# Turning y: a sum on VectorE and block transposes in place of a two-diagonal matmul

**Profiler page.** One profiled execution on the slowest core, in us unless ns is written; L12 is line 12 of the kernel. 1 busy time (PEld: TensorE's weight loads), 2 busy tenths in 40 slices (PEclk: granted clock), 3 DMA queues, 4 the chain that ended last, 5 costly groups with the idle time before them and its releaser, 6 DMA issues.

```text
span 2228.7 us, 36133 instructions
## 1 busy us (share of the span) xinstructions
PE 2099.2 (94%) x11458; PEld 1796.1 (81%) x11458; DVE 1444.0 (65%) x1738; ACT 1040.3 (47%) x1373; POOL 387.3 (17%) x211
## 2 busy tenths in 40 slices
PE   9998999999998899999998999999999999679996
PEld 7887787787898788778788988778889987458996
DVE  3665778876455577886656667887655566645454
ACT  3343555654344365554424545555433345653333
POOL 2453033441000013334000002334200000000000
PEclk8999999999999999999998999999999999989998
DMA  4222655542563755653266475555237376864733
GB/s 150 76 75 77 236 180 192 196 161 85 174 185 124 254 195 197 209 191 118 88 205 193 164 246 198 199 198 180 95 117 218 120 220 232 286 214 126 222 130 104
DMA packets 227861, 380.61 MB, mean 171 GB/s; under 512 B 82148, under 2 KB 147684, under 8 KB 225636
## 3 DMA queue, kind: packets, MB, share of 16 engines
q1 hardware_dynamic: 226532, 369.99, 51.4%
q0 software_dynamic: 1152, 8.39, 1.0%
HBM read 344.77 MB, written 33.55 MB: 170 GB/s over the span
## 4 chain that ended last, share of the span: by engine, by line
PE 58%; DVE 13%; issue 8%; ACT 8%; DMA 5%; POOL 4%; SPq 2%; DVEq 0%; ACTq 0%; POOLq 0%
PE banks L662 17%; PE banks L663 17%; PE banks L664 17%; DVE w_lo_t L1307 6%; DMA raw<-in_adapter_w 3%; ACT w_hi_t L1044 3%; POOL scratch L614 3%; PE banks L770 2%; PE banks L771 2%; DVE row_max L1359 1%; DVE scratch L1355 1%; PE banks L788 1%; DVE row_sum L1363 1%; POOL raw L604 1%; ACT scratch L1075 1%
## 5 line engine op out<-in xcount | busy, mean ns | idle before, releaser
L1307 DVE TENSOR_TENSOR w_lo_t<-raw,w_hi_t 128x1024 fp32r<-128x1024 f32 x576 | 746.8, 1317 | 103.3 <-ACT w_hi_t L1044 91.8
L1044 ACT ACTIVATE w_hi_t<-raw 128x1024 fp32r<-128x1024 f32 x576 | 594.0, 1054 | 336.6 <-PE banks L664 239.7
L662 PE MATMUL banks<-ha_hi,w_hi_t 128*128 128x512 f32 (+1 forms) x1536 | 569.4, 371 | 26.2 <-DVE ha_lo L1307 12.2
L664 PE MATMUL banks<-ha_hi,w_lo_t 128*128 128x512 f32 (+1 forms) x1536 | 559.1, 364 | 0.0
L663 PE MATMUL banks<-ha_lo,w_hi_t 128*128 128x512 f32 (+1 forms) x1536 | 559.0, 364 | 0.0
L662 PEld LDWEIGHTS banks<-ha_hi,w_hi_t 128*128 128x128 f32 x1536 | 293.1, 191 | 81.6 <-issue 24.4
L664 PEld LDWEIGHTS banks<-ha_hi,w_lo_t 128*128 128x128 f32 x1536 | 293.1, 191 | 41.0
L663 PEld LDWEIGHTS banks<-ha_lo,w_hi_t 128*128 128x128 f32 x1536 | 293.3, 191 | 37.8
L662 PE MATMUL banks<-yy,w_hi_t 128*128 (+1 forms) x768 | 264.4, 344 | 21.0 <-issue 12.0
L663 PE MATMUL banks<-yy,w_hi_t 128*128 (+1 forms) x768 | 261.2, 340 | 0.2 <-issue 0.2
L664 PE MATMUL banks<-yy,w_lo_t 128*128 (+1 forms) x768 | 260.9, 340 | 0.0
(11 more groups left out here) (140 smaller groups left out, 2681.9 us busy)
## 6 DMA issues: line engine op xcount, KB each, us to landing
raw<-in_adapter_w SPq DMA_DIRECT2D x256, 512.0 KB, 4.4
raw<-in_w SPq DMA_DIRECT2D x192, 512.0 KB, 3.4
qk_land<-in_wq SPq DMA_DIRECT2D x32, 512.0 KB, 5.0
qk_land<-in_wk SPq DMA_DIRECT2D x32, 512.0 KB, 5.8
raw<-in_wv SPq DMA_DIRECT2D x32, 512.0 KB, 4.0
raw<-in_wo SPq DMA_DIRECT2D x32, 512.0 KB, 4.8
y_dram<-yy SPq DMA_DIRECT2D x32, 512.0 KB, 6.3
yy<-y_dram SPq DMA_DIRECT2D x32, 512.0 KB, 7.0
```

Source lines behind the costliest of these rows:

```text
L662: pe.matmul(dst, l_hi, r_hi, start=start, stop=False)
L664: return pe.matmul(dst, l_lo, r_hi, start=False, stop=stop)
L1044: return act.activation(dst, src, ACT.Copy)
L1307: return dve.tensor_tensor(dst, src, hi.bitcast(F32), ALU.subtract)
```

**Old kernel.**

- median of 3 runs: 2225.08 us (2221.24 to 2226.35)
- profiled execution: 2230.42 us, span 2228.7 us
- TensorE matmul (PE) busy: 2099.2 us, 94%
- TensorE weight load (PEld) busy: 1796.1 us, 81%
- VectorE (DVE) busy: 1444.0 us, 65%
- ScalarE (ACT) busy: 1040.3 us, 47%
- GpSimd (POOL) busy: 387.3 us, 17%
- mean granted TensorE clock: 0.972

**Reference program.**

```python
def cond(x, ids, W):            # W[16, 64, 64], one token mixer per sequence
    return einsum("bct,bcd->bdt", x, W[ids])
def adapter(x, ids, W):         # W[16, 1024, 1024], one matrix per sequence
    return einsum("bij,bkj->bik", x, W[ids])
x = x + attention(cond(x, ids0, Wc), Wq, Wk, Wv, Wo)   # 16 heads, rotary, causal
y = adapter(x, ids1, Wa)
x = x + experts(y)   # a router takes 2 of 3 experts per sequence by its first token
                     # and by the ratio of mean |y| over two ranges of tokens
```

**Change tried.** ScalarE now copies only the lower 64 rows of the two banks to `y_nat` and counts `y_low`. A new function `add_y` on VectorE adds the upper 64 rows, straight from the banks, to that copy and counts `y_copied`, which still releases the banks and the turn. TensorE's turn takes 64x128 blocks of `y_nat`: the first by a matmul with a 64x64 unit matrix, the other seven by transposes. `add_y` is put into VectorE's queue at seven places.

```diff
@@ -286,7 +286,7 @@
         pt_done, pt_hi, pt_lo = sem("pt_done"), sem("pt_hi"), sem("pt_lo")
         pv_done, o_hi, o_lo = sem("pv_done"), sem("o_hi"), sem("o_lo")
         x1_hi, x1_lo = sem("x1_hi"), sem("x1_lo")
-        y_copied, abs_summed = sem("y_copied"), sem("abs_summed")
+        y_low, y_copied, abs_summed = sem("y_low"), sem("y_copied"), sem("abs_summed")
         yt_done, y_hi, y_lo = sem("yt_done"), sem("y_hi"), sem("y_lo")
         lt_done, lt_copied = sem("lt_done"), sem("lt_copied")
         router_mm, router_exp, picked_mm = sem("router_mm"), sem("router_exp"), sem("picked_mm")
@@ -785,8 +785,8 @@
                 if b > 0:
                     wait_turned(k, b - 1)
                 for c in range(NC):
-                    mm = pe.matmul(banks[:, TB[1], c * T:c * T + T], y_nat[:, c * P:c * P + P],
-                                   cst[:, C_TWO:C_TWO + T], start=True, stop=True)
+                    turn = pe.transpose if c else (lambda out, x, unit: pe.matmul(out, x, unit, start=True, stop=True))
+                    mm = turn(banks[:, TB[1], c * T:c * T + T], y_nat[0:T, c * P:c * P + P], ident[0:T, 0:T])
                 mm.then_inc(yt_done, 1)
 
             def wait_turned(k, b):
@@ -1101,7 +1101,8 @@
 
             def copy_y(b, done, pair):
                 act.wait_ge(gemm_done, done)
-                copy(y_nat, banks[:, pair[0]:pair[0] + 2, :].rearrange("p a n -> p (a n)")).then_inc(y_copied, 1)
+                low = banks[T:2 * T, pair[0]:pair[0] + 2, :].rearrange("p a n -> p (a n)")
+                copy(y_nat[0:T, :], low).then_inc(y_low, 1)
 
             def turned_y(k, b):
 
@@ -1382,6 +1383,12 @@
                                 ot_hi[r, m, :].rearrange("p (n t) -> p n t", n=NP))
                 ins.then_inc(o_lo, 1)
 
+            def add_y(count, pair):
+
+                y = banks[0:T, pair[0]:pair[0] + 2, :].rearrange("p a n -> p (a n)")
+                dve.wait_ge(y_low, count)
+                dve.tensor_tensor(y_nat[0:T, :], y, y_nat[0:T, :], ALU.add).then_inc(y_copied, 1)
+
             def turned_y(k, b):
                 dve.wait_ge(y_hi, k.batch + (b + 1))
                 dve.wait_ge(abs_summed, k.batch + (b + 1))
@@ -1524,6 +1531,8 @@
             def project(pos0, blk, batch, use, split_next):
 
                 for j, (b, n) in enumerate(WO):
+                    if j == NWO - 1:
+                        add_y(blk * BB + 1, YB)
                     lo_piece(pos0 + j + 3, (j + 3) % RING)
                     if b != "o":
                         continue
@@ -1581,6 +1590,7 @@
                         .then_inc(drained[f % 2], 1)
 
                 if k.last:
+                    add_y(k.batch + BB, SB)
                     turned_y(k, BB - 1)
                 else:
                     softmax_sum(k.slab + (NC - 1))
@@ -1639,8 +1649,11 @@
 
                 if last:
                     turned_y(k, 0)
+                    add_y(k.batch + 2, SB)
                     for b in range(FIRST, BB):
                         for c in range(NC):
+                            if c == 0 and b > FIRST:
+                                add_y(k.batch + b, adapter_banks(k, b - 1)[0])
                             ahead((b - FIRST) * NC + c)
                             if c == 4:
                                 turned_y(k, b - 1)
@@ -1655,6 +1669,8 @@
                     slab = k.slab + m
                     if m >= NWOVEN:
                         off = slab_pos(m)
+                        if m == NWOVEN:
+                            add_y(k.batch + BB, YB)
                         softmax_sum(slab - 1)
                         rotate(0, k.pos + (off + 1))
                         rotated_lo(slab, 0, k.use[0] + (2 * m + 2))
@@ -1672,6 +1688,8 @@
                         continue
                     for w, piece in enumerate(order(m)):
                         off = slab_pos(m) + w
+                        if piece == "q" and m > 0:
+                            add_y(k.batch + (m + FIRST), YB)
                         ahead(off)
                         if piece == "q":
                             if m > 0:
```

**After the run.** Run time went up by 1.1%.

The changed kernel takes 2250.59 us (2248.44 to 2252.28), against 2225.29 us before: 1.0113 times as long, 95% interval 1.0096 to 1.0131, about 25 us slower. The forecast was 2224 us, 2209 to 2239.

A forecast was written before the change was run, and what follows sets the result against it. TensorE, busy for 94% of the span, was taken to bound the kernel. Woven slabs +2 us, block ends -2, block starts -2 and last block +1 summed to -1 us: 2224 us, range 2209 to 2239.

The forecast's parts named there:

- The price of a turn: TensorE's turn of one batch's y: 1.71 us falls to 0.96, removing 0.75 us a turn, 24 us over 32 turns.
- TensorE bounds the kernel, so what leaves its queue is worth its full price.: Whole kernel: TensorE is busy 94% of the span, so removed work counts fully wherever no new wait takes it back.
- The add in the woven slabs: 15 turns: TensorE arrives 0.75 us early, starts about 1.2 late; -0.3 to +0.5 us per slab, together about +2 us.
- At the start of a block the add hides partly: -2 us.: Six turns at block starts: VectorE's add is partly hidden, giving -2 us for the six.
- The end of a block: The three turns of the last batch of a block have room for the add: -2 us.
- The last block: Adapter pieces wait 20.7 us for low parts, so little gain; last turn pays the add before the router: +1 us.
- The strongest other way: Each woven slab pays the whole 1.2 us with nothing given back: +13 us, 2238 us; slower overall had chance 0.30.

**Why the prediction was wrong.**

The kernel became 25 us slower (2225.3 to 2250.6 us, ratio 1.0113) where 1 us faster was forecast. The main cause is that VectorE's add holds TensorE up for about half a microsecond at the start of each of the first three blocks, and TensorE then runs at half its clock for some 17 us. The three starts, from the turn of a block's first sequence to that of its third, take 204.5 us in place of 186.4, +18.1 us. With the adds of the woven slabs left out they still took 201.3 us, and with no add at all 181.9: the adds at the starts cost 19.4 us, the first woven add of each block some 3, and the shorter turns give back 4.5. In the other twelve woven slabs the adds make up +10.2 us, and behind them the shorter turns give back 2.5 us.

- **The price of a turn.** Forecast was 0.75 us less (1.71 to 0.96 us). It fell by 0.92 us, to 0.79: the transposes of 64 rows are 0.074 us apart (seven in 408.68 to 409.20 us), where 0.107 was taken from the old records. Right in mechanism; the gain was a little undersized.
- **"TensorE bounds the kernel, so what leaves its queue is worth its full price."** This failed in the woven slabs. With no add on VectorE and only the transposes left, twelve slabs took 380.7 us, before 380.0. TensorE is busy for 94% of the span, but the waits point to a round through the softmax on VectorE, ScalarE and GpSimd that sets a slab there; the trace before showed it as small waits for GpSimd's probabilities and the next low part, 0.35 and 0.40 us a slab. What TensorE saved became a longer wait for GpSimd, 0.7 to 0.8 us. No run shortened that round itself, so the reading rests on these waits. That whole kernel without adds took 2212.3 us, 0.9952 of before (0.9934 to 0.9970): so of the 24 us that the turns could have given, some 10 arrive (0.0048 of 2221 us).
- **The add in the woven slabs.** The forecast was that TensorE arrives 0.75 us early and starts 1.2 us late, -0.3 to +0.5 us a slab in the end. The wait itself was right: 1.83 us shown, behind the row maximum. Per slab it came to +0.85 us (10.2 / 12), more than the range. The step that was missing is the operation behind the add: the low part of the next weights, which had started 0.16 us ahead of GpSimd's operation and taken 1.22 us, now starts 0.97 us after it (420.08 against 419.11) and takes 2.93 us, to 423.01; TensorE waits another 0.80 us for it. In three of the twelve slabs the clock fell to half for 3.4 us behind the wait for the add instead, and they are 0.55 us longer than the other nine, which cost +0.70 us each. With the adds of the woven slabs alone left out, the twelve slabs took 380.2 us again; with the some 3 us in the starts, all fifteen come to about +13 us, where +2 was forecast.
- **"At the start of a block the add hides partly: -2 us."** This is the step that failed by most: +18.1 us, or some +15 without the woven add that lies in this stretch. A wait was priced by its own length. It is short indeed, 0.53 us at the first start. But 1.7 us behind it, at 275.1 us, the granted clock fell to 0.50, and it stayed there to 292.2 us, through small matmuls of 128 columns and 4.3 us into the long ones of 512 columns, which began at 287.9. Two runs tie it to the wait. Without any add the clock stays full there and the starts take 181.9 us, transposes and all. And in the kernel before, with nothing changed but one more 1.21 us operation on VectorE ahead of the first turn of a block, TensorE waits 0.60 us, the same half clock appears, and the kernel takes 2246.8 us, ratio 1.0090 (1.0063 to 1.0118).
- **The transposes don't do it.** With all turns as matmuls and the adds kept, the half clock stays at all three starts and the kernel is slower still, 2273.1 us. In the changed kernel itself the third fall came ahead of the block's first turn (1363.98 against 1364.26 us).
- **The first add is enough, but not the only way to the fall.** With the add left out for the first sequence of each block alone, the kernel took 2239.5 us, and the clock still fell, after a wait of 0.38 us for a copy by ScalarE and 0.55 us before the next add began (280.03 against 280.58 us). Without any add the wait at that place was 0.26 us and there was no fall. At all eighteen starts with a fall, in six kernels, a wait of 0.38 us or more stood among the 128-column matmuls; at the six without one, in two kernels, the longest wait there was 0.26 us. Length alone doesn't decide: in the kernel before a wait of 0.71 us, with matmuls of 512 columns behind it, left the clock at 1.00. What exactly decides it stays open.
- **The end of a block** (-2 us forecast, -2.5 measured) was right. **The last block** (+1 us) can't be told from the differences between profiles. Its two waits of a turn for the add are there, 7.2 us together; before, TensorE stood idle 5.5 us ahead of matmuls of these turns.
- **The strongest other way** was put at 2238 us, with the woven slabs paying in full, 18 us in fifteen of them. They did pay, about 13 us; the half clock came on top, and it was not among the ways considered.

At the starts the granted clock was 0.50 or 1.00 in every window that holds no change of level, with 21 matmuls in 4 us against 39. The Trainium skill's page "TensorE: Matmul & The Clock Gate", Part 1, lists these two states as 1.2 and 2.4 GHz. The trace agrees, with 0.50 and 1.00 of full speed.

**What to carry to other kernels.**

In a run of short matmuls a wait of half a microsecond may cost ten times its length (here 19.4 us for three starts), so look at the granted clock in windows on both sides of every new wait, and price the stretch at both levels. A busy share of 94% doesn't say that a stage is bound by that engine: small waits at one place in every round of a loop can mean that the round is set elsewhere, and time saved then turns into a longer wait. When an operation is put into another engine's queue, price the one behind it too, at the time at which it will then run.

**What the runs showed of the hardware that was not expected.**

At half clock TensorE was busy without a gap (4.00 of 4.00 us in the windows from 276 to 292 us) and yet stayed at half; in the kernel before with the added operation it stayed so from 278 to beyond 294 us. In the changed kernel the level came back at 292.2 us, 4.3 us after matmuls of 512 columns followed those of 128.

VectorE's subtraction of one piece of weights takes 1.22 us when it starts 0.16 us ahead of GpSimd's operation, and 2.93 us when it starts 0.97 us behind it: it then ends 1.08 us after GpSimd does (423.01 against 421.93). GpSimd's operation takes 1.90 us where no subtraction runs beside it (at 483.18 us before, and at 482.75 us after, beside an add), and 2.81 and 2.82 us in the two orders. The Trainium skill's page "SBUF — State Buffer", section "SBUF: two separate sides", calls the port pair of the two engines an exclusive lock, in which the later one waits for the whole instruction of the other; of VectorE's operations it names those with two inputs there, as the subtraction has. For the subtraction the trace comes near that, with 1.85 us of GpSimd's operation left when it began and 1.71 us added to it. But GpSimd's operation, which began first, is 0.92 us longer as well, so here the first one doesn't keep its own time, and the measurement decides.
